# Routing half of the tokens inside the layer before, and all sums of routed rows on one engine

### Which function is being tuned?

```python
x = x + 0.5 * _L0_ffn_ref(norm(x))    # dense 256x256 + top-2 of 8 low-rank experts (rank 16)
x = x + _L0_attn_ref(norm(x))         # causal attention, 16 heads, relu weights
x = x + 0.5 * _L0_ffn_ref(norm(x))    # the same low-rank layer again
x = x + 0.5 * _L1_ffn_ref(norm(x))    # mixture of experts, below
x = x + _L1_attn_ref(norm(x))         # smear: gated store, scan with decay 0.95, gated load
x = x + 0.5 * _L1_ffn_ref(norm(x))

def _L1_ffn_ref(x, ...):
    scores = sigmoid(x @ gate_w.T) + gate_b           # 16 experts
    weights, indices = top_k(scores, 4); weights = weights / weights.sum(-1)
    shared_out = (silu(x @ w1s) * (x @ w3s)) @ w2s    # hidden size 176
    routed_out = sum over the 4 of weight * (silu((x @ w1[e]) * (x @ w3[e])) @ w2[e])
    return shared_out + routed_out
```

### Which lines change?

The second low-rank layer moves into the first mixture's stage. As soon as one of its groups 0 to 3 is finished (`ROUTED_FIRST`), DVE norms it, PE forms its router's logits, DVE chooses experts and slots, and GpSimd sends groups 0 to 2 (`SENT_FIRST`) while the layer goes on. The shared expert then takes groups 4 to 7 first. One group instead of two is sent in the second block; the second weights are loaded in the block before, and the tables of tiles are made in the second block. In smear and in the last stage DVE sums all four tiles of a group. The low-rank layers' loops are written out, and a group is normed one step earlier. In the routed experts PE loads its expert numbers for every 4 tiles (8 numbers) and not for every 12 (16 numbers). The routing functions are the old ones as methods of a class.

```diff
-LATE_GROUPS = 2
+LATE_GROUPS = 1
+ROUTED_FIRST, SENT_FIRST = 4, 3
...
 def lora_ffn(...):   # DVE, step n
+                for n in range(GROUPS + 3):
+                    if live(n + 1, GROUPS):
+                        normalize(n + 1)
...
+                    if leads(n - 5):
+                        routing.choose(dve, n - 5)
                     if live(n - 3, GROUPS):
...
+                        if leads(h):
+                            dve.wait_ge(stats_ready, h + 1)
+                            norm.of_tiles(runs, GT * h, GT, run_work[:, 0:GT], run_bits[:, 0:GT])
+                            for t in range(GT * h, GT * (h + 1)):
+                                norm.apply_tile(X, dispatch.rows(h)[:, t % GT, 0:DIM], t).then_inc(rows_ready, 1)
+                    if leads(n - 5):
+                        dve.wait_ge(lora_made, min(n, GROUPS))
+                        routing.place(dve, n - 5, rank_cols)
...
+                @block.gpsimd
+                def _(pool):
+                    dispatch.send(pool, range(SENT_FIRST))
...
   # ScalarE, step g: between the copy of twT and the exponential
+                    if leads(g - 4):
+                        for t in range(GT * (g - 4), GT * (g - 3)):
...
+                            act.wait_ge(tile_turned, t + 1)
+                            nc.scalar.copy(tile_T[t % 2][:, :, :], pairs_of_rows(ps_tile[:, 0:DIM])).then_inc(tile_ready, 1)
...
+                    if leads(g - 4):
+                        routing.score(act, g - 4, logits(0, GT).rearrange("p (t e) -> p t e", t=GT))
...
   # TensorE, step g: between the dense products of group g - 2
+                            if leads(g - 4):
+                                if j:
+                                    tile_logits(GT * (g - 4) + j - 1)
+                                turn_tile(GT * (g - 4) + j)
...
 shared_and_dispatch:
+    order = list(range(GT * routed, TILES)) + list(range(GT * routed))
...
+                for rows, k, rows_of in (...):   # the second weights, here now
+                    sp.dma_start(w2_lo[rows, k, :, :].bitcast(F32), of[rows_of, :, :]).then_inc(second_loaded, 16)
+                sp.wait_ge(second_loaded, 16 * 3)
...
-                dispatch.send(pool, range(GROUPS - LATE_GROUPS))
-                dispatch.wait_sent(pool, GROUPS - LATE_GROUPS)
+                dispatch.send(pool, range(sent, GROUPS - LATE_GROUPS))
...
 expert_tiles, TensorE:
-                    if p == 0:
-                        from_tile = max(i - 4, 0) if isinstance(i, int) else i - 4
-                        number = min(i + long_turn, count) - from_tile if isinstance(i, int) else long_turn + 4
+                    if p % GT == 0:
+                        from_tile = max(i - GT, 0) if isinstance(i, int) else i - GT
+                        number = min(i + GT, count) - from_tile if isinstance(i, int) else 2 * GT
...
 Combine:
-    def add_last_tiles(self, pool):
...
-        dve.wait_ge(self.last_added, 2 * u + p + 1)
...
 smear:
-        combine = Combine(nc, sem, "sm_combine", sb, X, norm, shares, y_dram, pool_tiles=2)
+        combine = Combine(nc, sem, "sm_combine", sb, X, norm, shares, y_dram)
...
 combine_and_store:
-        combine = Combine(nc, sem, name, sb, X, norm, shares, y_dram, pool_tiles=1)
+        combine = Combine(nc, sem, name, sb, X, norm, shares, y_dram)
...
 macaron_kernel:
-                norm.finish(sem, "ffn2")
-                lora_ffn(nc, "ffn2", sem, X, norm, w_lora, w_dense, w_b[:, :], ident[:, :], iota8)
...
-            moe(nc, sem, "moe1", X, norm, ident[:, :], inp, (x_slots, y_dram), shares)
+            moe(nc, sem, "moe1", X, norm, ident[:, :], inp, (x_slots, y_dram), shares, follows_lora=True)
```

More of the change, by code:

```diff
@@ L120, in _, with of_tiles @@
                 self.finish_on_scalar(act)
[L122 to L127, removed]
+    def of_tiles(self, chain, first, n, work, bits):
+        vec = self.nc.vector
+        s = self.stats[:, bass.ds(first, n), :]
+        mean, var, rstd = (a[:, bass.ds(first, n)] for a in (self.mean, self.var, self.rstd))
         vec.tensor_tensor(mean, s[:, :, 1], s[:, :, 4], ALU.add)
@@ L183, in lora_ffn, with leads, rank_cols, logits @@
         dense_made, out_made, added = sem(name + "_dense_made"), sem(name + "_out_made"), sem(name + "_added")
+        if ahead:
+            routing, dispatch, gate_w = ahead
+            tile_T = [sb(f"tile_T{p}", [P, KD, P]) for p in range(2)]
+            run_work, run_bits = sb("run_work", [P, TILES // 2]), sb("run_bits", [P, TILES // 2], I32)
+            ps_tile = ps("ps_tile", [P, 512])
+            stats_ready, run_links, rows_ready, tile_turned, tile_ready = (
+                sem(f"{name}_{n}") for n in ("stats_ready", "run_links", "rows_ready", "tile_turned", "tile_ready"))
+        def leads(g):
+            return ahead and 0 <= g < ROUTED_FIRST
+        def rank_cols(a, b):
+            return ps_lora[:, 1, 2 * LA + a:2 * LA + b]
+        def logits(a, b):
+            return ps_tile[:, DIM + a * EXPERTS:DIM + b * EXPERTS]
         def lora_cols(j, a, b):
@@ L259, in step, with turn_tile, tile_logits @@
                         act.wait_ge(xT_made, g + 1)
-                        nc.scalar.copy(xT[:, p], ps_xT[:, :, :]).then_inc(xT_ready, 1)
-                steps(act, GROUPS, step, tail=2, head=2)
+                        nc.scalar.copy(xT[:, g % 2], ps_xT[:, :, :]).then_inc(xT_ready, 1)
+                    if leads(g - 4):
+                        routing.score(act, g - 4, logits(0, GT).rearrange("p (t e) -> p t e", t=GT))
             @block.tensor
             def _(pe):
-                def step(u, p):
-                    g = 2 * u + p
+                def turn_tile(t):
+                    pe.wait_ge(rows_ready, t + 1)
+                    if t % GT == 0 and t:
+                        pe.wait_ge(routing.scores_ready, t // GT)
+                    for k in range(KD):
+                        last = nc.tensor.transpose(ps_tile[:, k * P:(k + 1) * P],
+                                                   dispatch.rows(t // GT)[:, t % GT, k * P:(k + 1) * P], ident)
+                    last.then_inc(tile_turned, 1)
+                def tile_logits(t):
+                    pe.wait_ge(tile_ready, t + 1)
+                    for k in range(KD):
+                        last = nc.tensor.matmul(logits(t % GT, t % GT + 1), tile_T[t % 2][:, k, :], gate_w[:, k, :],
+                                                start=(k == 0), stop=(k == KD - 1), skip_group_check=True)
+                    last.then_inc(routing.logits_ready, 1)
+                for g in range(GROUPS + 2):
                     if live(g, GROUPS):
@@ L281, in step @@
                             pe.wait_ge(tw_ready, h)
+                        if leads(g - 5):
+                            routing.rank(pe, g - 5, rank_cols)
                         for j in range(GT):
                             for k in range(KD):
-                                last = nc.tensor.matmul(lora_cols(j, 0, LA), xT[:, q, k, j * P:(j + 1) * P],
+                                last = nc.tensor.matmul(lora_cols(j, 0, LA), xT[:, h % 2, k, j * P:(j + 1) * P],
                                                         w_lora[:, k, :], start=(k == 0), stop=(k == KD - 1))
@@ L787, with load_and_finish_norm @@
 FIRST_PIECE = 4
-def load_shared(nc, sem, name, norm, loads):
+def load_and_finish_norm(nc, sem, name, norm, loads, scaled=()):
     norm.prepare_finish(sem, name)
@@ L809, in _ @@
             norm.finish_on_vector(dve)
+            if scaled:
+                dve.wait_ge(loaded, 16 * len(loads))
+            for w, factor in scaled:
+                nc.vector.tensor_scalar(w, w, factor, None, ALU.mult)
 def pairs_of_rows(t):
@@ L822, in __init__ @@
         self.slots_ready = sem(name + "_slots_ready")
-        self.scattered = [sem(f"{name}_scattered{n}") for n in range(GT)]
+        self.early_sent, self.late_sent = ([sem(f"{name}_{n}_sent{j}") for j in range(GT)] for n in ("early", "late"))
     def rows(self, g):
@@ L851, in shared_and_dispatch @@
+def shared_and_dispatch(nc, sem, name, X, norm, ident, inp, ws13, ws2, w13, w2_lo, routing, dispatch, routed, sent):
+    order = list(range(GT * routed, TILES)) + list(range(GT * routed))
+    late_routed = GROUPS - routed
     cols = 2 * HID + EXPERTS
@@ L922, in _ @@
                                        ).then_inc(hT_ready, 1)
-                    if s % GT == 1 and live(s // GT - 1, GROUPS):
+                    if s % GT == 1 and live(s // GT - 1, late_routed):
                         g = s // GT - 1
[L925 to L928, removed]
+                        routing.score(act, routed + g, logits[:, g % 2])
                     if live(s - FIRST_PIECE, len(pieces)):
@@ L936, in _, with normalize @@
             def _(dve):
-                chain = Chain(dve, links, 16 * GROUPS)
-                chain.item(0)
-                def normalize(t):
+                def normalize(n):
+                    t = order[n]
```

(121 more changed lines are left out.)

332 lines of the change are left out of this document (153 added, 179 removed).

### Where does the old version spend its time?

The page is one execution under the profiler, slowest core; times in us unless marked ns, Lnnn a source line. Parts: engine busy times, 40 slices in busy tenths (PEclk is TensorE's granted clock), DMA queues, the critical chain, the costliest instruction groups (busy, mean ns, idle before and its releaser), DMA issues. The chain is left out here.

```text
span 1972.4 us, 38968 instructions
## 1 busy us (share of the span) xinstructions
PE 1429.6 (72%) x9504; PEld 1114.3 (56%) x9505; DVE 1338.9 (68%) x3681; ACT 831.3 (42%) x2114; POOL 782.3 (40%) x951
## 2 busy tenths in 40 slices
PE   3979999998797830299999907797840199999900
PEld 3968333335695620299999903355630199999900
DVE  5854677775585871288888868975880288888867
ACT  1134666664123621266666602123630266666600
POOL 0000443443000776444444465400776444444443
PEclk9989899999798975599999957998985599999955
DMA  3028344440002534644444352201533644444356
GB/s 119 1 86 266 116 97 94 95 94 7 0 1 60 162 128 143 212 128 123 126 125 123 107 199 86 86 0 57 160 129 132 223 126 124 123 127 125 107 203 233
DMA packets 170787, 229.47 MB, mean 116 GB/s; under 512 B 66294, under 2 KB 123990, under 8 KB 170070
## 3 DMA queue, kind: packets, MB, share of 16 engines
q1 hardware_dynamic: 139142, 149.90, 27.4%
q0 software_dynamic: 26112, 73.44, 10.2%
q10 hardware_dynamic: 5456, 5.25, 0.8%
HBM read 134.10 MB, written 103.28 MB: 120 GB/s over the span
## 5 line engine op out<-in xcount | busy, mean ns | idle before, releaser
L835 POOL DMA_INDIRECT x_slots<-moe_early_rows,moe_slot_i x192 | 200.2, 1043 | 293.4 <-DVE moe_slot_i L986 236.1
L1284 PE MATMUL moe_routed_ps_x<-ident,moe_late_rows 128*128 128x128 f32 x576 | 112.6, 277 | 242.6 <-DMA moe_late_rows<-x_slots 220.4
L1197 POOL DMA_INDIRECT y_rows<-moe_late_rows,work x192 | 186.0, 969 | 257.6 <-DVE moe_late_rows L1262 250.5
L606 DVE TENSOR_SCALAR at_w<-at_s 128x1024 f32<-128x1024 f32 x144 | 174.9, 1222 | 66.0 <-PE at_s L625 65.4
L1294 PE MATMUL moe_routed_ps_h<-moe_w_hi,moe_routed_xT_hi 128*128 x576 | 212.3, 369 | 0.3
L1284 PEld LDWEIGHTS moe_routed_ps_x<-ident,moe_late_rows 128*128 128x128 f32 x576 | 69.8, 141 | 248.1 <-DMA moe_late_rows<-x_slots 221.4
L576 ACT ACTIVATE at_w<-at_s,threshold 128x1024 f32<-128x1024 f32 x144 | 160.7, 1117 | 88.1 <-PE at_s L625 88.1
L1315 PE MATMUL moe_routed_ps_y<-moe_w_hi,moe_routed_hT_hi 112*128 x576 | 186.6, 324 | 1.2 <-DVE moe_routed_hT_hi L1255 1.2
L1294 PE MATMUL moe_routed_ps_h<-moe_w_lo,moe_routed_xT_hi 128*128 x576 | 187.3, 325 | 0.0
L1294 PE MATMUL moe_routed_ps_h<-moe_w_hi,moe_routed_xT_lo 128*128 x576 | 187.0, 325 | 0.0
L1242 DVE TENSOR_TENSOR moe_routed_xT_lo<-moe_routed_ps_x,moe_routed_xT_hi 128x256 fp32r<-128x256 f32 x288 | 122.0, 424 | 93.3 <-ACT moe_routed_xT_hi L1211 85.2
(11 more groups left out here) (235 smaller groups left out, 3688.6 us busy)
## 6 DMA issues: line engine op xcount, KB each, us to landing
moe_late_rows<-x_slots SPq DMA_DIRECT2D x288, 128.0 KB, 2.3
parts<-pr_parts SPq DMA_DIRECT2D x16, 1024.0 KB, 6.1
sm_sm_combine_rows<-y_rows SPq DMA_DIRECT2D x32, 512.0 KB, 5.2
combine_rows<-y_rows SPq DMA_DIRECT2D x32, 512.0 KB, 6.5
moe_w_lo<-in_w SPq DMA_DIRECT2D x64, 176.0 KB, 2.6
Q<-parts SPq DMA_DIRECT2D x96, 64.0 KB, 2.5
K<-parts SPq DMA_DIRECT2D x96, 64.0 KB, 3.3
at_Q<-parts SPq DMA_DIRECT2D x96, 64.0 KB, 2.5
```

The costliest lines, as they stand in the source:

```text
L606: evacuate(dve, it, k, 1, lambda out, s: nc.vector.tensor_scalar(out, s, -THRESHOLD, 0.0, ALU.add, ALU.max))
L835: self.nc.gpsimd.indirect_dma_start(out=self.x_slots[:, :], out_offset=bass.IndirectOffsetOnAxis(ap=self.slot_i[:, g, j, k:k + 1], axis=0) ...
L1197: nc.gpsimd.indirect_dma_start(out=y_dram[:, :], out_offset=bass.IndirectOffsetOnAxis(ap=dest[i % DESTS], axis=0), in_=y[i % Y_WAYS], in_o ...
L1284: last = nc.tensor.transpose(ps_x[p % 2][:, k * P:(k + 1) * P], rows[p % ROWS_AHEAD][:, k * P:(k + 1) * P], ident)
```

### What were the times without the change?

| | us |
|---|---|
| median of three runs | 1974.21 |
| profiled execution, its own time | 1974.22 |
| its span | 1972.4 |
| DVE busy | 1338.9 (68%) |
| GpSimd (POOL) busy | 782.3 (40%) |
| TensorE (PE) busy | 1429.6 (72%) |

### What did the forecast say?

It took the sends to bound the first dispatch, then the shared expert, and loads the last stage. Gains of 11 + 3 + 15 + 11 less 5 make 35 us: 1939 us, range 1908 to 1960.

### Faster or slower?

New time over old: 0.9714, so faster.

The changed kernel takes 1916.76 us (median of four runs, 1914.48 to 1921.13) beside 1974.07 us for the kernel before: a ratio of 0.9714, 95% interval 0.9696 to 0.9732, or 57 us less. The profiled execution took 1921.13 us, with a span of 1918.9 us; the two spans are 53.5 us apart.

A forecast was written before the change was run, and what follows sets the result against it.

The forecast's parts named there:

- the number loads: Routed experts of both mixtures: PE's more frequent loads of expert numbers cost perhaps 5 us in all.
- The sends set the end: First dispatch: 96 sends at 1.34 us each set its end, for some 50 us only they are at work.
- The net of 11 us for the first mixture: First mixture with its low-rank layer: 65 us gained after the layer, 54 us paid in it, 11 us net gain.
- 65 us gained behind the low-rank layer: After the low-rank layer: about 85 us of sending leave, but only some 65 us of it are gained.
- 54 us paid in it: Low-rank layer: 42 us for routing four groups, 3 for the last norm, some 10 for in-order waits; put at 54.
- The forecast's floor: First dispatch: with sends moved away, the shared expert's own 105 us set the end of the stretch.
- The sums: Smear and last stage: DVE summing all tiles with GpSimd idle gains 15 us and 11 us.
- the loads become the limit of the last stage: Last stage: 128 sums would take 58.6 us, so the loads of rows become the limit; 11 us gained.
- The second mixture: Second mixture: it keeps its 128 sends in a row and gains 3 us.

### Why was the prediction right, and where its terms were off?

The forecast was 1939 us, faster, with a range of 1908 to 1960; the kernel took 1916.76 us. Direction and range were right, and so was the mechanism. The gain was 57 us where 35 were forecast: the first mixture was put far too low, the number loads too cheap, and the two errors offset each other in part.

**The main cause.** Two things make the kernel faster, of like size. Three of the first mixture's eight groups are now sent inside the low-rank layer, so its sends no longer run on after everything else has finished: with the low-rank layer put back outside and nothing sent in it, the kernel took 1943.49 us, 26.7 us more. And GpSimd no longer holds DVE up while routed rows are summed: with GpSimd's share of the sums put back, it took 1951.06 us, 34 us more (22 us in its trace). Against them stand PE's expert-number loads in the routed experts: with one load for 12 tiles again the kernel took 1903.49 us, so that part of the change costs 13.3 us. That makes some 48 of the 57 us. No run separates the rest. With the layer outside, the stretch from the norm after attention to the first routed tile still took 9.5 us less than before the change, so about as much as is missing lies in one late group instead of two, the earlier load of the second weights and the tables made later, together.

**"The sends set the end" was right, and it is the sends, not the arithmetic.** With the same groups routed inside the layer but all sends left to the shared expert's block, the kernel took 1964.17 us, 47 us more than the changed one: the layer still pays for routing, and the late group, which is sent in the second block, starts at 800.9 us instead of 758.2.

**The net of 11 us for the first mixture was the step that was furthest off: it was 35.7 us by the traces.** It was the difference of two large terms, 65 us gained behind the low-rank layer and 54 us paid in it, and each was off by 11 to 12 us in the same direction.
- Gained: from the shared expert's start to the first routed transpose the time fell from 213.9 to 137.9 us, 76 us where 65 were forecast. The term that the forecast left out is the time between the blocks. Before, GpSimd's last early send ended at 764.4 us, all engines then stood still, and the first late send began 10.6 us after it; now the sends are over 22 us before the block ends, and the first late send begins 0.7 us after its end. Why the gap takes 10 us no run shows; it is there wherever the sends end last.
- The forecast's floor came out right by luck. It said that the shared expert's own 105 us would set the end of the block, and the block took 106.1 us (651.4 to 757.5 us). But the shared expert's work was done after 93.4 us (at 744.8): with the routing of four groups gone from the block, and the table of tiles moved behind it, DVE finishes a tile every 2.54 us in its second half, where four tiles with routing had taken 12.15 us, 3.04 each. What set the end is the sync engine's wait of 16.2 us for the second weights, which the forecast did not see; no engine computes in the last 12.7 us of the block.
- Paid: the low-rank layer was forecast to grow by 54 us and grew by 41.9 (85.0 us from its first normed row to its last statistics before, 126.9 us from its first normed row to the norm behind those statistics after). DVE's busy time in it rose from 57.35 to 94.49 us: without the 3.3 us of the last norm that is 8.5 us for each of four groups, where 10 were estimated; its idle time rose from 27.7 to 32.5 us, 5 us where 10 were estimated. What lies at the layer's two ends (loads, barriers and, before the change, that last norm) is 1.6 us shorter in all.

**The number loads were put at 5 us and cost 14.7 us by the traces, 13.3 by the run.** The forecast said that they cost something and didn't look at the break that each load makes in PE's work: before, the tile at which 16 numbers were loaded took 3.17 us instead of 2.01. Three loads of 8 do not cost half as much each: 12 tiles took 25.87 us instead of 25.29.

**The sums were put at 15 us in smear and 11 in the last stage; the two traces give 15.4 and 10.4.** That is closer than the runs can confirm: putting GpSimd's share back cost 34 us by the medians and 22 by the trace, and smear took 190.5 and 197.9 us in two traces between which nothing in it was changed. The reason given, that nine sums take 4.12 us with GpSimd idle and 9.91 with it busy, is the cause: when DVE summed all tiles and GpSimd did the same operations on scratch data that nobody waited for, the kernel took 1996.07 us, and the sums went from 479 to 760 ns. So it is not the wait for GpSimd's tiles that was saved in the main (DVE had waited 4.8 us for them in smear, and at most 1.0 us in the last stage), it is the time in which both engines work. The forecast's remark that the loads become the limit of the last stage is borne out only in part: DVE waits 23.6 us for rows there, but it had waited 20.8 before, and 15.2 of the 23.6 lie before its first sum.

The Trainium skill, page "SBUF — State Buffer", section "SBUF: two separate sides", says that DVE and GpSimd share a pair of ports which one of them holds for a whole instruction, and that a DVE operation with two SBUF inputs is among those that need it against a GpSimd operation that reads SBUF. The traces agree: the sums in smear, with two inputs in SBUF, took 808 ns on average where GpSimd summed two tiles of each group and 479 where it summed none. The 808 is a mixture: 29 of those 64 sums overlapped a tensor operation of GpSimd's and took 1203 ns, the other 35 took 480. The single longest took 2220 ns, 1.74 us above its time alone, which is less than the 1.97 us of one GpSimd product.

The second mixture gained 5.4 us where 3 were forecast. It keeps its sends in a row, with the gap of 10.1 us behind them, and from 1425 to 1475 us of the span still only GpSimd works.

### What carries over to other kernels?

Look for a stretch in which one engine works alone, and ask what the earliest moment is at which its work could have started: it is worth moving into a stage whose other engines are full if that stage grows by less than the lone stretch shrinks, 42 us against 76 here. Handing a share of DVE's sums to GpSimd was no split here, since both worked on tiles in SBUF at once: compare one operation's duration with GpSimd idle and busy before counting the help. Where PE sets the pace, as in the routed experts here, loads of register values on its queue are worth keeping few and large.

Moving work out of a stretch shortens it only down to what ends next: the block that had ended on sends now ends on a weight load that was issued last, 12.7 us after the last computation. Look for that next end before the change is sized.

### What did the runs show of the hardware?

- GpSimd's tensor operations stretch some DVE operations and not others. With them at work the means in smear rose: the sums from 479 to 808 ns, the norm of a row tile (one input in SBUF, scalars by partition) from 406 to 555 ns, the gated load from 692 to 877 ns. The product that reads PSUM stayed at 688 and 687 ns, the addition of 128x1024 from PSUM at 1218 and 1216, and the statistics at 414 and 412.
- GpSimd's indirect sends hardly stretch the norm of a tile: in the first mixture it took 405 ns before the change, with sends beside most of the tiles, and 407 to 414 ns in the changed kernel's low-rank layer and shared block; the longest single one there took 471 ns, and one in the second mixture 569. One send is 0.96 us busy and 0.30 us of issue.
- The other way round, a DVE operation with two SBUF inputs holds a send up. In the second block of the first mixture, after the change, two sends that began inside DVE's 128x2304 table operations (2.56 us each) took 2.75 and 2.18 us and ended 0.84 us after them; beside the 128x2160 reduction between the two, with one input, a send took 0.96 us.
- PE's load of 8 expert numbers holds it up by 0.37 to 0.65 us, one of 16 by 1.16 us (a tile's 2.37, 2.65 and 3.16 us less 2.00), though the table of numbers had been written at 766.4 us of the span, some 100 us before the loads measured.
- Between two blocks GpSimd stood still for 10.6 us (before) and 10.1 us (with the layer outside, and in the second mixture after the change) when its own sends had ended last. Where they were over 22 us before the block's end, it sent again 0.7 us after it.
